# Preactivated group-norm and quantised 3x3 convolution: filter forms moved ahead of image 1's statistics, and image 1's load held back

## What was changed

SyncE waits for the third of image 0's five loads before it issues the loads of images 1 to 3. ScalarE copies the third group of form filters (`filters(2)`) and makes the end filters (`end_filters`) ahead of image 1's sum, and takes image 1's centre after image 2's sum. VectorE subtracts the head of image 1's top rows two operations sooner. TensorE makes the third group of filters ahead of the first direct piece, takes image 1's mean after the second piece, and has other counts of the matmuls whose result is not used (`warm`).

```diff
@@ block.sync
                 sp.dma_start(xt[:, 0, lo:hi], x_d[0, :, lo:hi]).then_inc(x0_in[n], 16)
+            sp.wait_ge(x0_in[2], 16)
             for i in range(1, B):
                 sp.dma_start(xt[:, i, :], x_d[i, :, :]).then_inc(x_in[i - 1], 16)
@@ block.scalar
             filters(0)
             filters(1)
+            filters(2)
+            end_filters()
             sums(1)
             affine(0, 0)
-            centres(1)
             edge_head(0, BOTTOM)
             form_head(0, 2)
             sums(2)
+            centres(1)
             affine(0, 1)
             form_head(0, 1)
             squares(1)
-            filters(2)
             form_head(0, 0)
             centres(2)
             variance(1)
             affine(0, 2)
-            end_filters()
             group_shift(1)
@@ block.vector
             add_direct(0, 3)
+            subtract_head(dve, 1, TOP)
             form_two(1)
             forms_ends(1)
-            subtract_head(dve, 1, TOP)
             lower(2)
@@ block.tensor
             pe.wait_ge(ws_ok, 1)
-            warm(36)
+            warm(56)
             pe.wait_ge(average_ok, 3)
             pe.wait_ge(part_ok, 1)
             group_average(ps[:, 7, 3:4], partial[:, 0:1], pivot_done)
-            warm(12)
+            warm(6)
@@ block.tensor
             form_weights(0)
             form_weights(1)
+            form_weights(2)
             direct(0, 0)
+            direct(0, 1)
             mean(1)
-            direct(0, 1)
-            form_weights(2)
             direct(0, 2)
```

## What the kernel has to compute

```python
x: (32, 128, 56, 56) f32;  w: (128, 128, 3, 3)

def _gn(v, G=32, eps=1e-05):
    g = v.reshape(B_, G, C_ // G, H_, W_)
    m = jnp.mean(g, axis=(2, 3, 4), keepdims=True)
    s = jnp.var(g, axis=(2, 3, 4), keepdims=True)
    return ((g - m) / jnp.sqrt(s + eps)).reshape(v.shape)

def _L0_conv_ref(x, w, gamma, beta, mean, var):
    fact = gamma * jax.lax.rsqrt(var + EPS)
    ws = w * fact[:, None, None, None]
    delta = jnp.max(jnp.abs(ws), axis=(1, 2, 3), keepdims=True) / QMAX
    wq = _quant_ste(ws, delta)                 # clip(round(ws / delta), -128, 127) * delta
    y = conv_general_dilated(x, wq, (1, 1), [(1, 1), (1, 1)], ('NCHW', 'OIHW', 'NCHW'))
    bias = beta - mean * fact
    d = delta[:, 0, 0, 0]
    y = y + (jnp.round(bias / d) * d)[None, :, None, None]
    return jnp.where(y >= 0, y, SLOPE * y)

x = x + _L0_conv_ref(_gn(x), w, gamma, beta, mean, var)
```

## Where the time went without the edit

| What | Value |
|---|---|
| time, median of 3 runs | 101.46 us (100.8 to 111.1) |
| the profiled execution, own time | 100.15 us |
| its span, slowest core (core 1) | 98.6 us (cores 97.3 to 98.6) |
| busy PE, DVE, ACT, POOL | 84.8, 84.0, 70.9, 20.7 us |
| chain of waits | PE 71%, DMA xt<-in_x 15%, ACT 5% |
| HBM read and written | 7.01 MB and 6.42 MB |
| mean granted TensorE clock, core 1 | 0.979 |

### One profiled run, no edit

One profiled execution on the slowest core, in us unless ns is written; L12 is line 12 of the kernel. 1 busy time (PEld: TensorE's weight loads), 2 busy tenths in 40 slices (PEclk: granted clock), 3 DMA queues, 4 the chain that ended last, 5 costly groups with the idle time before them and its releaser, 6 DMA issues.

```text
span 98.6 us, 1998 instructions; the slowest of 8 cores (97.3 to 98.6 us)
## 1 busy us (share of the span) xinstructions
PE 84.8 (86%) x554; PEld 53.2 (54%) x554; DVE 84.0 (85%) x153; ACT 70.9 (72%) x93; POOL 20.7 (21%) x33
## 2 busy tenths in 40 slices
PE   0039299769999979999999999999999999999960
PEld 0039298336555635555655655555565555555860
DVE  3347995898999999999997799999899999995730
ACT  2364650699999999999957999997339999207430
POOL 5986194000000320006062006000020000700000
PEclk9999957999999999999999999999999999999998
DMA  1989999999304003000040000302900006930466
GB/s 10 254 194 313 312 301 305 329 363 341 136 0 163 0 0 160 9 0 3 0 163 0 0 7 15 148 3 114 374 0 7 7 0 252 407 155 0 169 275 214
DMA packets 3467, 13.57 MB, mean 138 GB/s; under 512 B 384, under 2 KB 1024, under 8 KB 3072
## 3 DMA queue, kind: packets, MB, share of 16 engines
q1 hardware_dynamic: 3456, 13.44, 39.8%
HBM read 7.01 MB, written 6.42 MB: 136 GB/s over the span
## 4 chain that ended last, share of the span: by engine, by line
PE 71%; DMA 15%; ACT 5%; SPq 3%; issue 2%; DVE 0%; ACTq 0%; DVEq 0%
PE ps L1068 47%; PE ps L1097 23%; DMA xt<-in_x 15%; ACT unused L425 3%; SPq L337 2%; PE ps L979 1%; ACT ps L491 1%; ACT wF L544 1%; SPq L333 1%; PE ps L993 1%; DVE xt L805 0%; ACT small L431 0%; ACT gvar L446 0%; ACT centre L433 0%; ACT centre L432 0%
## 5 line engine op out<-in xcount | busy, mean ns | idle before, releaser
L1068 PE MATMUL ps<-head,wT 128*128 128x392 f16 (+2 forms) x153 | 45.2, 321 | 0.7 <-DVE head L663 0.6
L1068 PE MATMUL ps<-rest,wT 128*128 128x392 f16 (+2 forms) x153 | 45.1, 321 | 0.0
L1097 PE MATMUL ps<-fhead,wF 128*128 128x392 f16 x72 | 23.8, 331 | 0.8 <-ACT wF L544 0.7
L1097 PE MATMUL ps<-frest,wF 128*128 128x392 f16 x72 | 23.8, 331 | 0.0
L1068 PEld LDWEIGHTS ps<-head,wT 128*128 128x128 f16 x153 | 14.9, 98 | 10.8 <-issue 1.8
L1068 PEld LDWEIGHTS ps<-rest,wT 128*128 128x128 f16 x153 | 14.9, 97 | 9.3
L491 ACT ACTIVATE ps<-ps,ybias,yscale 128x392 f32<-128x392 f32 (+2 forms) x17 | 10.6, 626 | 10.0 <-PE ps L1068 9.8
L984 PE MATMUL ps<-ident 128*128 128x128 f16 x70 | 6.8, 281 | 6.5 <-ACT ws L512 6.5
L732 DVE SCALAR_TENSOR_TENSOR frest<-form,scale,fhead 128x784 f16<-128x784 f32 x12 | 12.2, 1025 | 0.0
L483 ACT ACTIVATE fhead<-form,scale 128x784 f16<-128x784 f32 x12 | 11.2, 943 | 1.2 <-POOL scale L403 1.2
L403 POOL TENSOR_TENSOR scale<-gvar,power 128x1 f32<-128x1 f32 x4 | 4.7, 1170 | 32.9 <-ACT gvar L446 31.6
(11 more groups left out here) (101 smaller groups left out, 104.0 us busy)
## 6 DMA issues: line engine op xcount, KB each, us to landing
xt<-in_x SPq DMA_DIRECT2D x3, 1568.0 KB, 17.7
out<-xt SPq DMA_DIRECT2D x4, 784.0 KB, 3.4
out<-xt SPq DMA_DIRECT2D x7, 392.0 KB, 2.4
xt<-in_x SPq DMA_DIRECT2D x3, 392.0 KB, 7.6
xt<-in_x SPq DMA_DIRECT2D x2, 196.0 KB, 7.2
packed<-in_weights SPq DMA_DIRECT2D x1, 290.0 KB, 3.0
packed<-in_weights SPq DMA_DIRECT2D x1, 288.0 KB, 5.0
out<-xt SPq DMA_DIRECT2D x1, 196.0 KB, 3.5
```

Of the source, the lines that this page charges most:

```text
L1068: ins = pe.matmul(piece_psum(i, k), wT[:, tap, :], part[:, b, at + dy:at + dy + hi - lo, dx:dx + W], start=(n == 0), stop=(n == len(order) ...
L1097: ins = pe.matmul(to, wF[:, dx, slot, :], part[:, i % RING, slot_rows(slot), dx:dx + W], start=(dx == 0 and part is fhead), stop=(dx == 2 ...
```

## Expected

TensorE was taken as the limit from 22 us on. Of at most 2.2 us saved, most returns through ScalarE; TensorE reaches image 1 about 0.6 us sooner, VectorE may return part: from 101.1 to 100.6 us, range 99.4 to 101.8.

## Timing with the edit

New time over old: 1.022, so slower.

The changed kernel took 103.31 us against 101.29 us, a ratio of 1.022 (95% interval 1.017 to 1.027): slower, though the interval leaves open whether by more than 2%. The profiled execution of after has a span of 101.8 us on its slowest core, core 2; before it was 98.6 us, on core 1. The mean granted TensorE clock is 0.98 to 1.00 on all cores of both (0.979 on core 1 before).

What follows compares the result with a forecast made beforehand.

Steps and rivals of the forecast that it cites:

- comes over a microsecond sooner and does not undo this: VectorE's subtraction for image 1's top rows, ending at 39.8 us before, comes earlier and leaves TensorE's 0.6 us gain intact.
- the pace: From 22 us on TensorE sets the time; it reaches image 1's first direct piece, at 39.97 us before, 0.6 us sooner.
- a gap of half a microsecond in the transfers: At image 1's held load, such a gap costs nothing: the image lands at 19.1 us, wanted at about 19.8.
- The strongest way to the other side: Held load empties transfers for 2 us; image 1's sum, squares and scale come 1.2 us later, giving about 101.9 us.
- an idle stretch that ends nothing: The longer warming by unused matmuls on TensorE only fills idle time that no later work waits on.

## Afterwards

### Why the prediction was wrong

The prediction gave 100.6 us, 0.5 us less than the 101.1 us that it took for the kernel before; the time was 103.31 us against 101.29 us, 2.2% more. "First head" below is VectorE's first write of image 0's `head`.

**The main cause of the loss, about half of it, is the new place of VectorE's subtraction for image 1's top rows.** Put back alone in the changed kernel, it takes the time from 103.31 to 101.97 us, and the ratio to the kernel before from 1.022 (1.017 to 1.027) to 1.011 (1.007 to 1.015); moved alone in the kernel before, it costs 1.0% (0.7 to 1.4). The subtraction reads `xn`, which ScalarE writes. Before, VectorE had two more form operations, 0.55 and 0.96 us, to do until then. Without them it reaches the subtraction too early and stands idle for 0.71 us on every core, and the form behind it keeps ScalarE waiting for 0.86 us. TensorE does get the subtraction's result sooner, but all that VectorE does behind it comes later, and so TensorE stands 1.41 us for image 0's ends on every core; with the subtraction back in its place, no core has that wait. The prediction put the move at nothing: it said that the subtraction "comes over a microsecond sooner and does not undo this". It asked when TensorE would want the result (39.97 us), and not when the operand would be there: the trace before had ScalarE's write from 36.92 us to about 37.99 us on the same core, and VectorE's first of the two forms began at 37.45 us. The loss could be read from these two times, at about half a microsecond.

**The step that failed under all of them was the pace.** The prediction took TensorE as the limit because the chain of waits was nearly all TensorE from 22 us on, and had it reach image 1's first direct piece 0.6 us sooner. With the new orders of ScalarE and TensorE alone in the kernel before, TensorE is indeed free for that piece sooner: 21.7 us behind the first head on all eight cores, where it was 21.8 to 22.5 us. But it then stands 1.01 us on every core until VectorE has finished the subtraction for the same rows, begins the piece at 22.7 us, and the kernel is 0.5% slower (0.2 to 0.9). The kernel before already had this wait, 0.29 to 0.34 us, on four of its eight cores. On the slowest core, from which the prediction was read, the subtraction ended 0.14 us before TensorE wanted it, so there was next to nothing to gain there. ScalarE's two copies put the sum of image 1 2.22 us behind VectorE's first head instead of 0.79 us on the core shown, and VectorE then waits 0.36 us for the first piece's activation, which stands behind the sum. In the kernel before VectorE was idle for 0.6 us in all from 17.45 to 52 us, and so a wait laid on it lasts to the end: from image 0's first end share to the end all nine kernels take 53.6 to 54.1 us, and what they differ in is when they get there. The chain said which engine ended last at each step (71% of it was TensorE); it did not say that another one had no slack.

**The held load was sized wrongly.** SyncE waits for the third of image 0's five loads before it issues image 1. The prediction allowed for a gap of half a microsecond in the transfers, and had image 1 land at about 19.1 us where it is wanted at 19.8. Held alone in the kernel before, the load costs 1.7% (1.2 to 2.3): between 11 and 13 us the core's transfers fall from 322 to 140 GB/s, and image 1's sum begins 2.2 us later on the core shown. The strongest way to the other side that the prediction named was this one, with 2 us of empty transfers and 101.9 us, and the gap was nearly of that size (1.7 us of transfers). That time lay just outside the stated range, and the prediction gave no figure for how much data is still to move when the third load lands. The trace with the load held alone gives it: 0.2 to 0.4 MB, about a microsecond's worth, where three eighths of the image would be two. In the whole change the held load costs less, since the longer warming and the two copies have already delayed the point where image 1 is wanted: on four of eight cores no wait for it is left, and on the other four it lengthens the stretch from the first head to image 0's ends from 28.9 us to 29.4 to 30.1 us. Without the hold all eight cores are at 28.9 us, and the changed kernel's ratio is 1.018 (1.015 to 1.022), which does not tell the hold's share from zero by times alone. The Trainium skill (DMA: Bandwidth & Descriptors, "Anatomy of one DMA — SWDGE (gpsimd) path") says that the DMA engines themselves wait on no semaphore, and that the wait happens on the issuing sequencer before dispatch. The trace agrees as far as it shows this: with the hold alone in the kernel before, SyncE issues image 1 at 10.07 us on core 6, and at 4.54 us without it.

**The longer warming delays the first scale, where the prediction had it fill "an idle stretch that ends nothing".** The unused matmuls stand in TensorE's list ahead of the average that gives VectorE its pivot, a group mean of image 0's first chunks. Fifty-six of them took 5.99 us in the changed kernel on its slowest core, 107 ns each, and the average came at 13.12 us where VectorE had its part ready at 10.9. VectorE stood 2.19 us. In the kernel before TensorE idled 1.74 us ahead of that average on core 1, the slowest, whose second load of weights came late; other cores had less room, 0.15 us on core 0 and none on cores 5 and 6. With the new counts alone the 56 took 5.34 us in the mean of the cores where the 36 had taken 3.80, and at 107 ns each the twenty more would take 2.1 us. The Trainium skill (TensorE: Matmul & The Clock Gate, "Wait — 56ns, not 53.3ns?") gives 106.7 ns from start to start for 128 columns at the lower level and 55.6 ns at the higher; by its figures the twenty would be an estimated 1.1 or 2.1 us, and the 107 ns of the trace fit the lower level, 1.2 GHz, although the profile's granted clock reads 1.00 in this stretch. The 1.5 us measured lie between the two. Alone, though, the new counts cost only 0.3% (0.0 to 0.6), although the first head came 0.75 us later in the mean of the profiled executions. Over the runs compared, the fastest core's span grew by 0.57 us and the slowest core's, which sets the time, by 0.29 us.

**Costs that cover each other, and one that does not.** Alone the four parts cost 0.3, 1.7, 0.5 and 1.0%, together 3.5%, where the whole costs 2.2%. The warming, the copies and the held load all delay the same event, image 1's sum, and the latest of them counts: with the old counts put back the first head comes 1.1 us sooner, the stretch behind it grows by 0.7 us, and the ratio, 1.020 (1.015 to 1.026), does not fall clear of 1.022. The subtraction's wait comes 15 us later, behind all of these, and it shows on every core. How the remaining 1.1% splits among the other three parts is not settled; no kernel with two of them was run.

### What to carry to other kernels

When two engines are both nearly always busy, a change that frees one of them may be worth nothing, as here, unless the other one gains as well: write down for each moved instruction when its operands are ready, and not only when its result is wanted. An operation moved forward in an in-order list can turn into a wait that stalls all behind it. A part that is cheap in the whole may be dear alone, and the other way round, so test both ways, and look at all cores before a fill-in is called free.

### What the runs showed of the hardware that was not expected

The granted clock column did not tell the two rates of the unused matmuls apart. Core 2 of the changed kernel, those matmuls alone (start:end, length, PE and PEld busy, granted clock, DMA share, GB/s):

```profile
7.30:9.30 2.00, 2.00 (x20) 2.00 (x21) 1.00 0.99 281
9.30:11.30 2.00, 2.00 (x21) 2.00 (x20) 1.00 1.01 287
11.30:13.20 1.90, 1.90 (x20) 1.80 (x18) 1.00 1.00 297
13.20:15.20 2.00, 1.58 (x26) 1.49 (x25) 1.00 0.87 276
```

The clock reads 1.00 in all four, while one matmul takes 100 ns in the first row and 61 ns in the last (1.58 us for 26). In the kernel before, on core 1, the column does fall: it reads 0.50 from 13.5 to 15.8 us, where 22 of these matmuls took 2.55 us, 116 ns each. So a low reading went with slow matmuls, but a reading of 1.00 did not rule them out. In these traces the rate of a stretch is read from count and busy time.

A load issued when the third of five loads had landed did not keep the transfers full. With the load held alone in the kernel before, on core 6, three eighths of image 0 had not been reported as landed at the issue, 588 KB by the sizes on the page and two microseconds' worth at 300 GB/s. Yet the rate fell to 140 GB/s between 11 and 13 us, from one to three microseconds after the issue at 10.07 us. By the bytes moved, 1.97 MB of the 2.20 MB of weights and image 0, only some 0.23 MB (at most 0.36 MB) were still to come at the issue. So about half of the last two loads had moved when the third was reported as landed. Whether that report comes late or the loads overlap, no row shows.
